# First cross-attention in 64-column products with keys and values in parts; polynomial attention on 64x64 blocks

### Which function is being tuned?

```python
# step 1: cross-attention to ctx, 256 rows for each sequence
scores = jnp.einsum('bhtd,bhsd->bhts', q, k) * scale + attn_mask[None, None, :, :]
probs = jax.nn.softmax(scores, axis=-1)
out = jnp.einsum('bhts,bhsd->bhtd', probs, v)
x = x + out.transpose(0, 2, 1, 3).reshape(B, T, E) @ Wo.T + bo

# step 2: causal attention with a polynomial for the exponential, 64 keys for 64 queries
s = jnp.einsum('bhqd,bhkd->bhqk', q, k)
attn = jnp.where(causal, 1.0 + s + 0.5 * s * s, 0.0)
o = jnp.einsum('bhqk,bhkd->bhqd', attn, v) / (jnp.sum(attn, axis=-1, keepdims=True) + EPS)
x = x + o.transpose(0, 2, 1, 3).reshape(b, t, dim) @ Wo.T
```

### Which lines change?

In the cross-attention each product of probabilities and values is split into two, one for each head of a pair: 64 columns of probabilities are loaded, 17 columns of values move, and the result goes to 64 of the 128 rows of its accumulator. The division by the sum then takes one pair of VectorE instructions for all 128 rows. The products that make keys and values are cut into parts, and the parts stand between the transposes and products of the groups. In the polynomial attention the keys of the two sequences are stored apart with zeros beside them, so that one 128x64 result holds the two diagonal blocks; squares and mask products are done on these blocks alone, the product with the values is 64 columns wide, and the order of the steps on all engines is new.

In the cross-attention, on VectorE and TensorE:

```diff
-                for h2 in range(2):
-                    rows = slice(h2 * T, (h2 + 1) * T)
-                    heads = ps_o[b][rows, 0:H * D1].rearrange("p (q h d) -> p q h d", h=2, d=D1)
-                    nc.vector.reciprocal(rz[rows, b, :], heads[:, :, h2, D]).then_inc(rz_ready, 1)
-                dve.wait_ge(rz_ready, 4 * a + 2 * b + 2)
-                for h2 in range(2):
-                    rows = slice(h2 * T, (h2 + 1) * T)
-                    heads = ps_o[b][rows, 0:H * D1].rearrange("p (q h d) -> p q h d", h=2, d=D1)
-                    ins = nc.vector.tensor_tensor(
-                        y[rows, b, :, :], heads[:, :, h2, 0:D],
-                        rz[rows, b, :].unsqueeze(2).to_broadcast([T, HG, D]), ALU.mult)
-                ins.then_inc(y_ready, 1)
+                heads = ps_o[b][:, 0:HG * D1].rearrange("p (q d) -> p q d", d=D1)
+                nc.vector.reciprocal(rz[:, b, :], heads[:, :, D]).then_inc(rz_ready, 1)
+                dve.wait_ge(rz_ready, 2 * a + b + 1)
+                nc.vector.tensor_tensor(y[:, b, :, :], heads[:, :, 0:D],
+                                        rz[:, b, :].unsqueeze(2).to_broadcast([P, HG, D]), ALU.mult)\
+                    .then_inc(y_ready, 1)
...
-                        mm = nc.tensor.matmul(ps_o[b][:, q * 2 * D1:(q + 1) * 2 * D1], probT[:, u % 2, g, ch, :],
-                                              v[:, ap, 2 * b + ch, 2 * q:2 * q + 2, :],
-                                              start=(ch == 0), stop=(ch == 1))
+                        for h2 in range(2):
+                            rows = slice(h2 * T, (h2 + 1) * T)
+                            mm = nc.tensor.matmul(ps_o[b][rows, q * D1:(q + 1) * D1], probT[:, u % 2, g, ch, rows],
...
-                    keys(p, pp, 0)
+                    keys(p, pp, 0, 0)
                 if live(e):
                     attended(e, 7, ep)
                 if live(a):
                     transposes(a, 0)
+                if live(p):
+                    keys(p, pp, 0, 1)
+                if live(a):
+                    transposes(a, 1)
+                    attended(a, 0, ap)
                 if live(p):
                     pe.wait_ge(xT_ready, p + 1)
                     for g in range(KC):
@@ -566,8 +569,6 @@
                                                   xT[:, pp, k, :], start=(k == 0), stop=(k == KC - 1))
                     mm.then_inc(q_done, 1)
                 if live(a):
-                    transposes(a, 1)
-                    attended(a, 0, ap)
                     transposes(a, 2)
                     attended(a, 1, ap)
                     transposes(a, 3)
@@ -578,10 +579,12 @@
                         pe.wait_ge(v_ready, 2 * NT)
                         pe.wait_ge(o_ready, e)
                     heads_transposed(e, 1)
+                if live(p):
+                    keys(p, pp, 1, 0)
                 if live(a):
                     attended(a, 2, ap)
                 if live(p):
-                    keys(p, pp, 1)
+                    keys(p, pp, 1, 1)
                 if live(a):
                     scores(a, 1, ap)
                     attended(a, 3, ap)
@@ -593,17 +596,26 @@
                     mm.then_inc(o_done, 1)
                 if live(p):
                     pe.wait_ge(k_ready, 2 * p + 2)
-                    values(p, pp, 0)
+                    values(p, pp, 0, 0)
                 if live(a):
                     transposes(a, 4)
                 if live(p):
+                    values(p, pp, 0, 1)
+                if live(a):
+                    transposes(a, 5)
+                    attended(a, 4, ap)
+                if live(p):
                     if live(e):
                         pe.wait_ge(o_ready, e + 1)
-                    values(p, pp, 1)
+                    values(p, pp, 1, 0)
                 if live(a):
-                    for u in (5, 6, 7):
-                        transposes(a, u)
-                        attended(a, u - 1, ap)
+                    transposes(a, 6)
+                    attended(a, 5, ap)
+                if live(p):
+                    values(p, pp, 1, 1)
+                if live(a):
+                    transposes(a, 7)
+                    attended(a, 6, ap)
                     if live(p):
```

In the polynomial attention: tiles, the clearing on GpSimd, VectorE (mask product, end of a step) and TensorE:

```diff
-        k2 = ph.sb("k2", [P, 2, 2, KC, 2, P], F32R)
+        k2 = ph.sb("k2", [P, 2, 2, KC * 2, 2, P + T], F32R)
         q2 = ph.sb("q2", [P, 2, 2, KC, 2, 2, P], F32R)
-        v = ph.sb("v", [P, 2, 2, H, D1])
-        square = ph.sb("square", [P, 2, 4, P])
-        w = ph.sb("w", [P, 2, 4, 4, P])
+        v = ph.sb("v", [P, 2, 2, H, 2, D1])
+        square = ph.sb("square", [P, 2, 8, T])
+        w = ph.sb("w", [P, 2, 4, 2, KC, 2, T])
         z, rz = ph.sb("z", [P, 2, H]), ph.sb("rz", [P, 2, H])
-        y = ph.sb("y", [P, 2, H, D])
-        yT = ph.sb("yT", [P, 2, KC, P])
+        y = ph.sb("y", [P, 2, 2, HG, D])
+        yT = ph.sb("yT", [P, 2, 2, P])
 
...
-            nc.gpsimd.memset(v[:, :, :, :, D:D1], 1.0).then_inc(ones_ready, 1)
+            nc.gpsimd.memset(k2[:, :, :, :, :, :].bitcast(F32), 0.0).then_inc(cleared, 1)
+            for b in range(2):
+                other = slice((1 - b) * T, (2 - b) * T)
+                pool.wait_ge(cleared, 2 * b + 1)
+                nc.gpsimd.memset(v[other, :, :, :, b, :], 0.0).then_inc(cleared, 1)
+                pool.wait_ge(cleared, 2 * b + 2)
+                nc.gpsimd.memset(v[b * T:(b + 1) * T, :, :, :, b, D:D1], 1.0).then_inc(cleared, 1)
+            pool.wait_ge(cleared, 5)
...
+            def weighted(a, ap, j):
+                dve.wait_ge(square_ready, 4 * a + j + 1)
+                wait(dve, pv_done, 4 * (a - 2) + j + 1)
+                nc.vector.scalar_tensor_tensor(w[:, ap, j, :, :, :, :].rearrange("p i g h t -> p (i g h) t"),
+                                               square[:, j % 2, :, :], 1.0,
+                                               mask[:, :].unsqueeze(1).to_broadcast([P, 8, T]),
                                                ALU.add, ALU.mult).then_inc(w_ready, 1)
...
                 if live(e, NP):
-                    added(2 * e, 0)
-                    normalised_heads(2 * e + 1, 1)
-                if live(p, NP):
-                    dve.wait_ge(k_high, p + 1)
-                    nc.vector.tensor_tensor(k2[:, pp, 1, :, :, :],
-                                            ps_b[:, :].rearrange("p (k i t) -> p k i t", k=KC, i=2),
-                                            k2[:, pp, 0, :, :, :], ALU.subtract).then_inc(k_ready, 1)
+                    for i in range(2):
+                        added(e, i)
                 if live(s, NP):
-                    statistics(s, par)
-                if live(a, NP):
-                    for u in range(2):
-                        weighted(2 * a + 1, 1, u)
-                if live(s, NP):
-                    normalise(s, par)
-                if live(a, NP):
-                    for u in (2, 3):
-                        weighted(2 * a + 1, 1, u)
-                if live(e, NP):
-                    added(2 * e + 1, 1)
-                if live(a, NP):
-                    normalised_heads(2 * a, 0)
+                    dve.wait_ge(rstd_ready, s + 1)
+                    wait(dve, xT_done, s - 1)
+                    for i in range(2):
+                        ins = nc.vector.tensor_scalar(xn[:, par, i, :], X[:, 2 * s + i, :], mv[:, par, i, 0:1],
+                                                      rstd[:, par, 1, i:i + 1], ALU.subtract, ALU.mult)
+                    ins.then_inc(xn_ready, 1)
...
+                for i in range(2):
+                    for g in range(KC):
+                        for n, (b, (x, z)) in enumerate((b, xz) for b in range(2) for xz in THREE_PASSES):
+                            for j in range(4):
+                                rows = slice(32 * j, 32 * (j + 1))
+                                first = (2 * i + g) * P
+                                mm = nc.tensor.matmul(ps_s[j][:, first:first + P], k2[rows, ap, x, 2 * g + i, :, :]
+                                                      .rearrange("p b t -> p (b t)")[:, b * P:(b + 1) * P],
+                                                      q2[rows, ap, z, g, i, :, b * T:(b + 1) * T],
+                                                      start=(n == 0), stop=(n == 5))
+                                if i == 1 and g == KC - 1 and n == 5:
+                                    mm.then_inc(s_done, 1)
+
+            def attended(e, ep, j):
+                pe.wait_ge(w_ready, 4 * e + j + 1)
+                if j == 0:
+                    wait(pe, x_updated, 2 * e)
+                for i in range(2):
+                    for g in range(KC):
+                        for h2 in range(2):
+                            hh = 4 * g + j
+                            mm = nc.tensor.matmul(ps_o[i][h2 * T:(h2 + 1) * T, hh * 2 * D1:(hh + 1) * 2 * D1],
+                                                  w[:, ep, j, i, g, h2, :],
```

(165 more changed lines are left out.)

78 lines of the change are left out of this document (41 added, 37 removed).

### Where does the old version spend its time?

The page is one execution under the profiler, slowest core; times in us unless marked ns, Lnnn a source line. Parts: engine busy times, 40 slices in busy tenths (PEclk is TensorE's granted clock), DMA queues, the critical chain, the costliest instruction groups (busy, mean ns, idle before and its releaser), DMA issues. The chain is left out here.

```text
span 2907.7 us, 53431 instructions
## 1 busy us (share of the span) xinstructions
PE 2378.8 (82%) x16646; PEld 1827.0 (63%) x16647; DVE 1521.5 (52%) x4278; ACT 1014.5 (35%) x2151; POOL 900.0 (31%) x1095
## 2 busy tenths in 40 slices
PE   5999999999699973429999999986876888847774
PEld 4888888888699963215555555545655787723332
DVE  4666666666477747302233333325654565557773
ACT  3565656565355510000012222221112444434442
POOL 2443344344101011466000000007763333204555
PEclk9999999999799965769999999995556798779996
DMA  3000001000530000424122222226661000000001
GB/s 110 26 32 26 24 24 32 24 24 17 174 103 0 0 30 34 166 108 160 51 74 76 77 77 76 78 83 231 221 218 23 7 7 7 6 29 1 0 0 58
DMA packets 149441, 182.98 MB, mean 63 GB/s; under 512 B 48369, under 2 KB 125042, under 8 KB 148082
## 3 DMA queue, kind: packets, MB, share of 16 engines
q1 hardware_dynamic: 113602, 116.86, 12.7%
q0 software_dynamic: 12288, 33.57, 3.2%
q10 hardware_dynamic: 23472, 31.54, 3.1%
HBM read 116.90 MB, written 62.91 MB: 62 GB/s over the span
## 5 line engine op out<-in xcount | busy, mean ns | idle before, releaser
L1785 PE MATMUL ex_ps_h<-moew_w,ex_xT 128*128 x576 | 288.5, 624 | 20.8 <-DVE ex_xT L1843 9.6
L427 ACT ACTIVATE xa_prob<-xa_neg_s,xa_neg_max 128x256 f32<-128x256 f32 x512 | 224.3, 498 | 132.2 <-DVE xa_neg_max L314 132.2
L508 PEld LDWEIGHTS xa_ps_o<-xa_v,xa_probT 128*128 128x128 f32 x2048 | 256.2, 195 | 7.8 <-issue 1.7
L508 PE MATMUL xa_ps_o<-xa_v,xa_probT 128*128 128x34 f32 x2048 | 257.5, 271 | 0.0
L1838 DVE TENSOR_TENSOR ex_g<-ex_act_g,ex_ps_h 128x256 f32<-128x256 f32 x144 | 60.7, 421 | 312.7 <-ACT ex_act_g L1818 312.7
L314 DVE CUSTOM_DVE_ANT_0 xa_neg_s<-xa_ps_s,xa_mask 128x256 f32<-128x256 f32 x512 | 190.6, 421 | 35.1 <-PE xa_ps_s L481 23.7
L1898 POOL COPY xb_idx<-moe_slot 128x4 int32 (+1 forms) x32 | 5.7, 178 | 572.3 <-POOLq L76 572.3
L434 ACT ACTIVATE xa_probT<-xa_ps_s 128x512 f32<-128x512 f32 x256 | 152.2, 594 | 80.8 <-PE xa_ps_s L492 77.5
L1785 PEld LDWEIGHTS ex_ps_h<-moew_w,ex_xT 128*128 128x128 f32 x576 | 98.5, 191 | 124.7 <-issue 124.7
L492 PE MATMUL xa_ps_s<-g_ident,xa_prob 128*128 128x128 f32 x1024 | 160.7, 280 | 2.1 <-ACT xa_prob L427 2.0
L1818 ACT ACTIVATE ex_act_g<-ex_ps_h 128x256 f32<-128x256 f32 x144 | 55.2, 383 | 295.6 <-PE ex_ps_h L1785 295.6
(11 more groups left out here) (296 smaller groups left out, 5213.5 us busy)
## 6 DMA issues: line engine op xcount, KB each, us to landing
expert_rows<-sa_zero SPq DMA_DIRECT2D x12, 1536.0 KB, 14.3
ex_xg<-expert_rows SPq DMA_DIRECT2D x144, 128.0 KB, 2.0
expert_outs<-ex_y ACTq DMA_DIRECT2D x144, 128.0 KB, 1.7
xa_ctxT<-in_ctxT_dram SPq DMA_DIRECT2D x32, 512.0 KB, 3.5
xb_ctxT<-in_ctxT_dram SPq DMA_DIRECT2D x32, 512.0 KB
xb_ctx_rows<-in_ctx_rows_dram SPq DMA_DIRECT2D x32, 512.0 KB
moew_w<-in_moe_w_dram ACTq DMA_DIRECT2D x8, 1024.0 KB
g_x<-in_x_dram SPq DMA_DIRECT2D x4, 1024.0 KB, 10.0
```

What stands on the lines that cost most here:

```text
L427: ins = nc.scalar.activation(prob[:, u % 2, i, :], neg_s[:, u % 2, i, :], ACT.Exp, bias=neg_max[:, u % 2, i:i + 1], scale=-1.0)
L508: mm = nc.tensor.matmul(ps_o[b][:, q * 2 * D1:(q + 1) * 2 * D1], probT[:, u % 2, g, ch, :], v[:, ap, 2 * b + ch, 2 * q:2 * q + 2, :], star ...
L1785: mm = nc.tensor.matmul(ps_h[1 - par][:, :], xT[:, 1 - par, k, :], c.w1[:, own, k, :], start=(k == 0), stop=(k == KC - 1))
```

### How long did it take before?

| what | value |
|---|---|
| time, median of 3 (lowest to highest) | 2911.98 us (2909.79 to 2912.14) |
| the profiled execution: its own time, its span | 2909.84 us, 2907.7 us |
| busy share of the span: TensorE, its weight loads, VectorE, ScalarE, GpSimd | 82%, 63%, 52%, 35%, 31% |
| mean granted TensorE clock | 0.863 |
| cross-attention: first to last product of probabilities and values | 46.1 to 755.7 us; 2048 records, 257.5 us busy |
| polynomial attention: first to last product of weights and values | 794.3 to 1049.3 us; 1024 records, 131.1 us busy |
| polynomial attention: score products (32x128 loaded, 256 columns moved) | 768 records, 31.5 us busy |
| polynomial attention: mask products on VectorE, squares on ScalarE | 128 of 687 ns, 128 of 596 ns |
| softmax attention of the second layer, 2300 to 2350 us: TensorE busy, granted clock | 42.23 of 50 us, 0.82 |

### What happened to the run time?

Run time went up by 1.3%.

The changed kernel takes 2952.61 us (median of 8 runs, 2933.01 to 2974.41), the one before 2912.66 us in the same comparison: a ratio of 1.0128, with a 95% interval from 1.0088 to 1.0167. It is slower; 2868 us had been forecast. The profiled execution took 2965.22 us, its span is 2963.3 us, and the mean granted clock is 0.833 in place of 0.863.

What follows compares the result with a forecast made beforehand. TensorE was taken to bound both stages, each at a clock near full. Savings of 28 us in the cross-attention and 16 us in the polynomial attention sum to 44 us, giving 2868 us, range 2820 to 2905.

Steps and rivals of the forecast that it cites:

- 28 us off the cross-attention: Cross-attention: 1.1 us a step, 35 us, saved by split probability-times-value products, less 7 us for a lower clock: 28 us.
- 16 us off the polynomial attention: Polynomial attention: cheaper value products, dearer scores, 1 us lost at the step's end; sixteen steps of 1.0 us give 16 us.
- 64-column products on the two halves of the array run together: Cross-attention: sixteen 128x64 records take 0.59 us against 0.81 for eight 128x128, saving 0.22 us a head group.
- The step that failed: Cross-attention: longer TensorE waits lower the clock, priced at 7 us off the 35 us saved.
- the strongest way to the other side: New waits drop TensorE's clock to about 0.82, 10 us lost in the polynomial attention: about 2960 us; chance of slower 0.10.
- fills gaps but removes no work: Cross-attention: moving keys and values between transposes fills gaps without removing work; no term of its own in the sum.
- The 35 us: Cross-attention: saving on the five head groups behind the wait for the low keys, 1.1 us a step.
- The score products: Polynomial attention: scores double to 96 products of half the columns, costing 4.1 us a step against 2.0 before.
- The lost time at the step's end: Polynomial attention: VectorE's additions and normalisation stand together there and the next transposition waits: 1 us lost a step.

### Why was the prediction wrong?

The prediction summed 28 us off the cross-attention and 16 us off the polynomial attention, for 2868 us; 2952.61 us were measured. The main cause is the granted clock of TensorE in the cross-attention. In every step TensorE waits for VectorE twice, 0.96 us for the low half of the keys (what their rounded copy leaves over) and 0.90 us for the queries in the step looked at; the clock then falls to half for 3 to 10 us, 7.6 on average, of a step of 25 us, and its mean there is 0.85 where it was 0.97. With twelve extra, useless products a step in front of those waits the clock stayed at 1.00, the stage went from 802.4 to 707.4 us and the kernel to 2875.61 us, though it had more work to do.

- That 64-column products on the two halves of the array run together was right: a group takes 0.58 us where it took 0.81. Twice as many records with half the columns each would have taken the same 0.81 us one after another, by an estimate from that rate. (The Trainium skill, "TensorEngine Tiling (Array Packing)", Key Properties, says that different tiles can load and multiply in parallel; these numbers agree.)
- The step that failed: 7 us were taken off for a lower clock from the longer waits. The clock cost more than ten times that: with the waits filled the kernel's median gave back 77 us, and the stage 95 us between the two profiled executions. The prediction did name this outcome as the strongest way to the other side, at about 2960 us with the clock at 0.82, and gave it too small a chance, 0.10 for any loss. That its 2960 us lie so near is luck: it had 40 us lost in the cross-attention and 10 in the polynomial attention, where 92.8 were lost and 39.3 gained. The trace before held the warning: the stage already had a wait of 0.8 us in every step and, in 12 of 27 steps, a fall of the clock of about 3 us (its mean was 0.97 and not 1.00). A change that lengthens waits in such a stage is to be priced at the lower clock first.
- The new order, in which parts of the keys' and values' products stand between transposes, was put at nothing: it "fills gaps but removes no work". That was wrong. It puts three key products, which wait for the queries, ahead of a product of probabilities and values that used to cover that wait: the queries, which had cost 2.2 us of waiting in 600 us, cost 11.3 us in 300. With these three key products put back behind that product, and nothing else changed, the kernel took 2873.54 us. The order alone, with the 128-column (wide) products of before, took 3030.80 us. And even with the clock held at 1.00 by extra products, the stage took 707.4 us in the new order and 662.9 in the old, both with 64-column (narrow) products.
- But the order isn't all of it. With the order of before the narrow products alone gave 2911.89 us, no measurable difference from the kernel before: there too TensorE ran ahead of VectorE, waited 1.04 us for the low keys, and the clock was 0.86. The cross-attention's loss of 41.9 us ate up what the polynomial attention had gained. Why the clock fell more often there than with the three products put back, where it was 0.94 with nearly the same two waits, stays open.
- The 35 us that were expected of the narrow products at an unchanged clock were too many. With the clock held at 1.00 by extra products and the order of before, narrow products gave 2821.88 us and wide ones 2844.96 us; the stage differs by 20.3 us, 0.63 us a step where 1.1 had been forecast. A group's product is 0.24 us shorter, but from the transposes behind it to the next product it is 0.12 us longer, and the waits, with the extra products in them, grow by about 0.4 us a step (the narrow kernel had eight extra products a step, the wide one six, which is part of it). (The Trainium skill, "TensorEngine Tiling (Array Packing)", Key Properties, says that a change of the tiling mode drains the engine; the longer time around the narrow products fits that, but no run here takes it by itself.)
- In the polynomial attention the direction was right and the size too small: 39.3 us and not 16. The score products were priced at 4.1 us a step from the softmax stage, where the mean clock is 0.82; here they take 2.83 us at full clock. The trace before had the same figure: the softmax stage's 96 score products take 2.83 us where the clock is full (2328.18 to 2331.01) and 5.31 us where it is at half (2305.24 to 2310.55), and 4.1 us mixes the two. The lost time at the step's end was about right: 0.81 and 0.36 us of waits against 1 us forecast.

Holding the clock is worth more in this stage than the change itself: extra products in front of the waits, with the wide products and the order of before, took the stage from 709.6 to 683.2 us and made the kernel 2.4% faster than before (0.9758, the new polynomial attention included); narrow products and extra ones, in the order of before, gave 662.9 us and 3.3% (0.9667).

### What carries over to other kernels?

Where the granted clock is a little under full, look at it microsecond by microsecond before anything makes TensorE faster: work taken away in front of a wait lengthens the wait, and the clock can take more than the work gave. When work is moved in an engine's fixed order, ask of each piece which wait it was covering. A wait that can't be shortened can be filled with products that nobody reads; where six stood in front of each wait here, about 0.2 us of waiting was still left, so they fitted into it.

### What did the runs show of the hardware?

Two waits of 0.96 and 0.90 us with one transposition between them were enough for the clock of TensorE to fall to 0.50, and with TensorE busy again it stayed there for about ten microseconds; behind waits of 0.89 and 0.98 us in the next step it was back after a little over three. The same kind of waits was thus followed by falls of different length, about 3, 7 or 10 us. In the kernel before, a wait of 0.8 us in each step was followed by a fall of about 3 us in 12 of 27 steps and by none in the others. In the polynomial attention two waits of 0.81 and 0.36 us in a step of 14 us left the clock at 1.00 in most steps, though not in all (0.86 from 950 to 1000 us). Two kernels with nearly the same two waits, 0.93 and 0.36 us, and 1.04 and 0.36 us, had 0.94 and 0.86, and the one with 0.94 had a third wait of 0.37 us besides: which pattern of waits brings the clock down was not settled here. With six extra products in front of each wait, and about 0.2 us of waiting left, the clock did not fall at all from 100 to 700 us.

Sixteen float32 records of 128x64 take 0.58 us from start to next start, eight of 128x128 with the same result take 0.81. The changed kernel's eight runs spread over 41 us (2933.01 to 2974.41), the four runs of each of the six kernels of the experiments over 6 to 10 us, whether or not their clock was held; where that difference comes from is open.
